# Both halves' routed experts on tiles of chosen tokens, and sliced first loads, in a one-core vision tower

### What is the reference?

```python
logits = xf @ Wr.T + expert_bias
rw = softmax(logits); topw, topi = top_k(rw, 2); topw = softmax(topw)
combine = sum(one_hot(topi, 8) * topw[..., None], axis=1)
shared = swiglu(xf, sW1, sW2, sW3)
h = silu(einsum('td,efd->etf', xf, eW1)) * einsum('td,efd->etf', xf, eW3)
eo = einsum('etf,edf->etd', h, eW2)
specialist = einsum('te,etd->td', combine, eo)
return X + shared + specialist
```

### What was edited?

The first half's routed experts take the same path of scatter, tiles and gather as the second half's; the dense units, the weight rows and their broadcast through DRAM go. Only the four shared units are left in each half. In the first half ScalarE takes the tiles' results out of PSUM, in the second VectorE does as before. The turned tiles 0 and 1 use other PSUM banks, and the wait for the norm (`drained`) stands behind the first tile's gate and up products. The first weights and images are loaded in four slices, and the first two product groups of the convolution run slice by slice; the second images are loaded ahead of the small tables.

```diff
+            for k in range(4):
+                load(w_conv[:, k, :], a["w_conv"][:, k, :], f"first_in{k}")
+                load(x_main[0][:, k, :], a["x_main"][0][:, k, :], f"first_in{k}")
+            load(w_convr[0:K_REST, :], a["w_convr"], "x_in0")
+            load(x_rest[0][0:K_REST, :], a["x_rest"][0], "x_in0")
+            load_x(1)
...
+            def conv_first():
+                for kk in range(4):
+                    pe.wait_ge(sem(f"first_in{kk}"), 32)
+                    for m in range(2):
+                        mm(ps[:, m, 0:CONV_N], w_conv[:, kk, m * P:(m + 1) * P], x_main[0][:, kk, :],
+                           start=(kk == 0), stop=False)
+                pe.wait_ge(sem("x_in0"), 32)
+                for m in range(2):
+                    mm(ps[:, m, 0:CONV_N], w_convr[0:K_REST, m * P:(m + 1) * P], x_rest[0][0:K_REST, :],
+                       start=False, stop=True).then_inc(sem("conv_ready"), 1)
...
+            def expert_tiles(s, drained, beside):
+                pe.wait_ge(sem("tiles_ready"), s + 1)
+                pe.wait_ge(sem("eh_ready"), 4 * s + 4)
+                turn_x(s, 0)
+                turn_x(s, 1)
                 w = {}
                 for j in range(SLOT_TILES + 2):
                     if j < SLOT_TILES:
                         w[j] = nc.tensor.value_load(tile_w[0:1, j:j + 1], min_val=0, max_val=(NEXP - 1) * EW)
+                        tile_gate_up(s, j, w[j])
+                    if j == 0:
+                        waits(drained)
                     if j >= 2:
+                        tile_down(s, j - 2, w[j - 2])
...
             router(0)
-            att0_qkv(1)
+            token_major(0)
+            att0_qkv(1, {3: lambda: slot_counts(0)})
             att0_gate(1)
             first_expert(0)
-            combine(0)
-            experts(0)
+            shared_expert(0)
+            expert_tiles(0, [("shared_used", 4)], {})
+            gather_experts(0)
             att0_channels(1)
             retention_stats(0)
...
+            for s in range(2):
+                scatter_tokens(s)
+                gather_tokens(s)
...
             router(0)
+            pick_weights()
             att, att_w = att0_scores(1), att0_weigh(1)
+            run(att, 3)
+            shared_expert(0, lambda n: run(att, (1, 1, 1, 4)[n]))
...
+            expert_tiles(0, {**{j: (lambda n=n: run(att, n)) for j, n in enumerate((2, 2, 2, 1, 1, 1, 1, 1, 1))},
+                             9: scores_done, 11: centre_v, 13: lambda: softmax_scale("att0", 1, 4),
+                             14: lambda: run(att_w, 3), 15: lambda: run(att_w, 2), 16: lambda: run(att_w, 2)})
+            scale_tokens(0)
             run(att_w)
             done("att0", 1)
+            add_experts(0)
             att0_gated(1)
```

More of the change, by code:

```diff
@@ L67 @@
 UNITS = [(c, NEXP, k) for c in range(2) for k in range(2)]
-UNITS += [(c, e, k) for c in range(2) for e in range(NEXP) for k in range(2)]
 NU = len(UNITS)
@@ L71 @@
 TOKENS = [(t, min(P, NH - t * P)) for t in range(5)]
-CHUNK_END = [max(n for n, u in enumerate(UNITS) if u[0] == c) for c in range(2)]
 def build(nc, a, out):
@@ L210, in build, with __init__, turn_bank @@
         pick = small[:, 440:450]
[L211 to L215, removed]
+        class Moe:
+            def __init__(self, s):
+                buf = qkv_of[s]
+                self.x_tok = buf[:, 0:5 * C]
+                self.y_tok = buf[:, 0:10 * C]
+                self.x_tile = [buf[:, 10 * C + n * C:11 * C + n * C] for n in range(XRING)]
+                self.x_cols = [buf[:, 14 * C + n * C:15 * C + n * C] for n in range(3)]
+                self.scaled = buf[:, 10 * C:15 * C]
+        moe_of = [Moe(0), Moe(1)]
+        def turn_bank(j):
+            return 4 + j if j < 2 else 0
         raw_f = [qkv_of[0][:, 0:2048], qkv_of[0][:, 2304:4352]]
@@ L354, in _ @@
             load(w_lq, a["la_wq"], "w_first_in")
-            for g in range(1, XRING):
+            for g in range(2, XRING):
                 load_x(g)
@@ L395, in _ @@
             load(wattn[:, 0:1024], a["l1_rot"], "w_l1_in")
[L396 to L418, removed]
+            for s in range(2):
+                base = SLOT_TILES * s
+                sp.wait_ge(sem("scattered"), 160 * s + 160)
+                for j in range(-6, SLOT_TILES + 3):
+                    n = j + 6
+                    if n < SLOT_TILES:
+                        after(sp, "x_turned", base + n - XRING + 1 if n >= XRING else 0)
+                        load(moe_of[s].x_tile[n % XRING], slots_x[n * P:(n + 1) * P, :], f"x_in{n % XRING}")
+                    if s == 1 and 0 <= j < 4:
+                        sp.wait_ge(sem("att2_gated"), 2)
+                        w, half = j // 2, slice(1024 * (j % 2), 1024 * (j % 2 + 1))
+                        load(raw_f[w][:, half], a[f"w{w + 1}"][:, half], "w_f_in")
+                    if j >= 3:
+                        n = j - 3
+                        sp.wait_ge(sem("y_tile"), base + n + 1)
+                        load(slots_y[n * P:(n + 1) * P, :], t_y[n % 2], f"y_out{n % 2}")
             for s in range(2):
@@ L454, in q_bias, with conv @@
                 last.then_inc(sem("w_products"), 1)
-            def conv(i, beside=None):
-                for g in range(2 * NCG):
+            def conv_first():
[8 more added lines that the diff above has]
+                       start=False, stop=True).then_inc(sem("conv_ready"), 1)
+            def conv(i, beside=None, first=0):
+                for g in range(first, 2 * NCG):
                     c, m = g // 2, g % 2
@@ L546, in norm_stats, with to_images @@
                     last.then_inc(sem("norm_stat"), 1)
-            def to_images(name, s, w, src, n, nt, banks, src_ready, drained=()):
+            def to_images(name, s, w, src, n, nt, banks, src_ready, drained=(), beside=None):
                 groups = (nt + 1) // 2
@@ L562, in to_images @@
                     last.then_inc(sem(name + "_ready"), 1)
+                    if beside and g in beside:
+                        beside[g]()
             spread = ident[:, :].rearrange("p (m r b) -> p r m b", m=2, r=2)
@@ L599, in class_stats @@
                 for k in range(2):
-                    last = mm(ps[:, 2, 0:2], avg[:, :], small[:, 2 * k:2 * k + 2], start=(k == 0), stop=(k == 1))
+                    last = mm(ps[:, 7, 0:2], avg[:, :], small[:, 2 * k:2 * k + 2], start=(k == 0), stop=(k == 1))
                 last.then_inc(sem("cls_products"), 1)
@@ L607, in class_query @@
                     for k in range(2):
-                        last = mm(ps[32 * q:32 * q + 32, 3, 0:QC], small[:, 16 + 64 * k:16 + 64 * k + 32],
+                        last = mm(ps[32 * q:32 * q + 32, 7, 0:QC], small[:, 16 + 64 * k:16 + 64 * k + 32],
                                   w_gq[:, k, q, :], start=(k == 0), stop=(k == 1))
@@ L632, in ln0_stats, with att0_qkv @@
                                                             ("kv_evac", NJ * 8 if s else NJ * 5)])
-            def att0_qkv(s):
+            def att0_qkv(s, beside=None):
                 to_images("qkv0", s, w_qkvg, xT, 256, T, X4, token_ready("ln0", s),
-                          [("w_attn_in", 48), norm("ln0", s, "out", 2)])
+                          [("w_attn_in", 48), norm("ln0", s, "out", 2)], beside)
             def att0_gate(s):
@@ L727, in router @@
                 last.then_inc(sem("logits_ready"), 1)
[L729 to L737, removed]
             def gate_and_up(s, n):
@@ L754, in first_expert @@
                     gate_and_up(s, n)
[L756 to L772, removed]
             def token_major(s):
@@ L812, in shared_expert, with turn_x, tile_gate_up, turn_h @@
                     last.then_inc(sem("edown"), 1)
-            def turn_x(j):
-                pe.wait_ge(sem(f"x_in{j % XRING}"), 32 * (ITERS * NCG // XRING) + 16 * (j // XRING + 1))
-                after(pe, "x_cols_ready", j)
+            def turn_x(s, j):
+                t_, base = moe_of[s], SLOT_TILES * s
+                pe.wait_ge(sem(f"x_in{j % XRING}"),
+                           32 * (ITERS * NCG // XRING) + 16 * (SLOT_TILES // XRING * s + j // XRING + 1))
+                after(pe, "x_cols_ready", base + j if j > 2 else 0)
                 for k in range(2):
-                    last = nc.tensor.transpose(ps[:, 0, k * P:(k + 1) * P], x_tile[j % XRING][:, k * P:(k + 1) * P],
-                                               ident[:, :])
+                    last = nc.tensor.transpose(ps[:, turn_bank(j), k * P:(k + 1) * P],
+                                               t_.x_tile[j % XRING][:, k * P:(k + 1) * P], ident[:, :])
                 last.then_inc(sem("x_turned"), 1)
-            def tile_gate_up(j, w):
-                pe.wait_ge(sem("x_cols_ready"), j + 1)
-                after(pe, "t_h_ready", j - 1)
+            def tile_gate_up(s, j, w):
+                t_, base = moe_of[s], SLOT_TILES * s
+                pe.wait_ge(sem("x_cols_ready"), base + j + 1)
```

(150 more changed lines are left out.)

96 lines of the change are left out of this document (32 added, 64 removed).

### What does the profiler show before the change?

How to read it: one execution, slowest core, us unless ns; L and a number is a source line. 1 busy time by engine, 2 the same in 40 slices (tenths; PEclk the granted TensorE clock), 3 DMA queues, 4 the chain that set the end, 5 groups by cost and what they waited for, 6 DMA issues and landing times. The chain is left out here.

```text
span 909.5 us, 13284 instructions
## 1 busy us (share of the span) xinstructions
PE 814.3 (90%) x5445; PEld 598.4 (66%) x5445; DVE 494.4 (54%) x844; ACT 275.0 (30%) x599; POOL 147.7 (16%) x152
## 2 busy tenths in 40 slices
PE   5999999999999899778798989897788799898788
PEld 3677676767667577667667868766566466756666
DVE  2233715453889989974716987864165345342320
ACT  0233233343433233244332121132234233123231
POOL 0225053140006314200001322200003100400000
PEclk9999999999999999789899999898877899999999
DMA  9812213120111200072102000000000241200000
GB/s 303 284 40 86 81 41 119 41 80 2 42 40 41 80 0 1 1 272 106 59 25 99 0 1 1 1 0 2 2 1 35 70 153 63 70 0 1 13 1 25
DMA packets 21077, 51.88 MB, mean 57 GB/s; under 512 B 3616, under 2 KB 12940, under 8 KB 20632
## 3 DMA queue, kind: packets, MB, share of 16 engines
q1 hardware_dynamic: 19352, 48.76, 15.4%
q0 software_dynamic: 1664, 2.27, 1.1%
HBM read 44.54 MB, written 6.44 MB: 56 GB/s over the span
## 5 line engine op out<-in xcount | busy, mean ns | idle before, releaser
L468 PE MATMUL ps<-arena 128*128 128x384 f32 x384 | 134.5, 494 | 10.3 <-DMA arena<-x_rest_dram 10.3
L495 PE MATMUL ps<-arena 128*128 128x257 f32 x576 | 130.9, 386 | 4.4 <-ACT arena L1159 3.4
L495 PEld LDWEIGHTS ps<-arena 128*128 128x128 f32 x576 | 109.4, 192 | 27.2 <-ACT arena L1159 8.8
L468 PEld LDWEIGHTS ps<-arena 128*128 128x128 f32 x384 | 73.7, 192 | 60.0 <-issue 12.6
L744 PE MATMUL ps<-yT,arena 128*128 128x272 f32 x320 | 82.7, 404 | 7.2 <-DVE arena L2266 6.3
L744 PEld LDWEIGHTS ps<-yT,arena 128*128 128x128 f32 x320 | 61.9, 196 | 22.2 <-issue 4.8
L1159 ACT ACTIVATE arena<-ps 128x514 f32<-128x514 f32 x72 | 43.0, 599 | 89.5 <-PE ps L495 84.1
L1558 POOL TENSOR_TENSOR arena<-arena 128x1152 f32<-128x1152 f32 x8 | 21.6, 2694 | 235.6 <-ACT arena L1145 235.6
L1144 ACT ACTIVATE arena<-ps 128x384 f32<-128x384 f32 x48 | 23.5, 489 | 116.5 <-PE ps L470 116.5
L1583 POOL TENSOR_TENSOR arena<-arena 128x272 f32<-128x272 f32 x32 | 26.9, 843 | 187.5 <-ACT arena L1380 181.2
L1674 DVE COPY arena<-arena 128x9 f32<-128x9 f32 x8 | 1.4, 172 | 78.4 <-PE ps L507 78.4
(11 more groups left out here) (341 smaller groups left out, 1377.4 us busy)
## 6 DMA issues: line engine op xcount, KB each, us to landing
arena<-x_main_dram SPq DMA_DIRECT2D x24, 768.0 KB
arena<-experts_dram SPq DMA_DIRECT2D x9, 768.0 KB, 11.2
arena<-x_rest_dram SPq DMA_DIRECT2D x24, 114.0 KB
arena<-weights_scratch SPq DMA_DIRECT2D x2, 1088.0 KB, 7.6
slots_x<-oT SPq DMA_DIRECT2D x1, 2048.0 KB, 13.6
arena<-slots_x SPq DMA_DIRECT2D x16, 128.0 KB
arena<-w_dram SPq DMA_DIRECT2D x4, 512.0 KB, 4.8
slots_y<-arena SPq DMA_DIRECT2D x16, 128.0 KB, 1.9
```

The costliest lines, as they stand in the source:

```text
L468: mm(ps[:, g % 2, 0:CONV_N], w_conv[:, kk, m * P:(m + 1) * P], x_main[r][:, kk, :], start=(kk == 0), stop=False)
L495: last = mm(ps[:, b + s, 0:KVN], patch_emb[:, kk, j * P:(j + 1) * P], w_kvc[:, kk, s, 0:KVN], start=(kk == 0), stop=(kk == 1))
```

### How long did it take before?

| what | value |
|---|---|
| time, median of 3 (lowest to highest) | 901.17 us (900.41 to 904.64) |
| the profiled execution, its time and its span | 911.45 us, 909.5 us |
| granted TensorE clock, mean | 0.946 |
| TensorE busy | 814.3 us (90%) |
| VectorE busy | 494.4 us (54%) |
| VectorE busy from 490 to 590 us (sum of five windows) | 81.8 us |
| ScalarE, GpSimd busy | 275.0 us, 147.7 us |

### What was expected?

TensorE, busy for 90% of the span, was taken to bound all three places of the change, with VectorE the second bound. 901.2 - 5 (start) - 12 (first half) - 3 (second half) = 881 us, range 868 to 893 us.

### Faster or slower?

Change in run time: -2.8%.

| | before | after |
|---|---|---|
| time, median of 4 | 902.14 us | 877.24 us |
| lowest to highest | 900.41 to 904.64 us | 876.74 to 878.64 us |
| the profiled execution, its time and its span | 911.45, 909.5 us | 877.12, 875.3 us |
| TensorE busy | 814.3 us (90%) | 774.9 us (89%) |
| VectorE busy | 494.4 us (54%) | 496.7 us (57%) |

The ratio of the times is 0.9724, with a 95% interval from 0.9697 to 0.9752: 24.9 us less. The profiled execution of before lies 9 us above its median and that of after on its median, so the two spans differ by 34.2 us. Where terms are weighed, the timed ratios decide; the traces tell where the time went.

A forecast was written before the change was run, and what follows sets the result against it.

The forecast's parts named there:

- The start: At the kernel's start, sliced loads and a first product consuming them fill about half of TensorE's 10.3 us wait: 5 us less.
- The first half's parts: First half's experts: 112 us of dense path become 96 us; with 4 us charged for VectorE, net 12 us less.
- 12 us of shared expert: First half's experts: four of the dense path's 36 units, the shared expert, remain on TensorE, about 12 us.
- 4 us before the first tile: First half: routing and scattering largely hide under query maps and shared expert; 4 us allowed ahead of the tiles.
- 53 us of tiles: First half: the routed work becomes 16 tiles, at the 53 us they cost the second half.
- a tail of 27 us: Behind the first half's last tile: uncovered gather issues, landing about 2 us, summing 6 us, lower clock 3 us; 27 us.
- 4 us for tiles that wait for VectorE: First half's tile loop: some 65 us of the other half's attention on VectorE must interleave with the tiles; 4 us charged.
- What ends the stage: End of the first half's expert stage: the uncovered gather forms the 27 us tail; VectorE is only a 4 us charge.
- The second half: Second half's tiles start ahead of the third norm's drain; two gate-and-up products fit in there: 3 us less.

### Why was the prediction right, and where its steps were not?

The time fell by 24.9 us to 877.24 us, and the forecast was 20 us and 881 us. The main cause of the gain is that the first half's 32 dense expert units, each some 2.7 us of TensorE or 88 us together, became 16 tiles of about 3.4 us, 53.8 us together; a tail of 28.6 us, in which TensorE mostly stands still, takes much of it back. In the traces, from the first shared unit to the turning of the other half's attention, the stage went from 112.4 us to 94.3 us. Timed as the last step of the change, it was worth 12.4 us, give or take 5.

**The start.** Predicted: half of a 10.3 us wait, 5 us. Measured with the sliced start alone: ratio 0.9941 (0.9907 to 0.9975), 5.3 us, give or take 3; the waits fell from 10.3 to 5.4 us, and to 6.4 us in the whole change. The term is right within what was measured.

**The first half's parts.** Predicted: 12 us of shared expert, 4 us before the first tile, 53 us of tiles, a tail of 27 us, and 4 us for tiles that wait for VectorE, 100 us; timed, 12 us less. Measured in the trace of after: 11.9 us (472.3 to 484.2), no wait before the first tile, 53.8 us of tiles (484.2 to 538.0), 28.6 us of tail (538.0 to 566.55), 94.3 us. The 4 us before the first tile did not exist: the ten scatters began at 462.5 us, 10 us ahead of the shared expert. Nor did VectorE hold up the tiles: TensorE waited 0.2 us for it in the loop, and 2.2 us for ScalarE. The timed size, 12.4 us, fits the forecast; the trace has 18 us.

**What ends the stage: this step failed.** The prediction built the tail from the gather (issues, landing, sum, low clock) and put VectorE beside the tiles as a small charge. The gather's chain came in at 25.3 us, counted from the last tile's end; it is hidden. VectorE's attention of the other half ends 3 us later and releases the next stage. With the ten gathers left out the kernel took 879.69 us, ratio 0.9716 against 0.9724: no gain, where a gather that set the end would have given 15 to 18 us. With five attention steps left out (about 14 us of VectorE) it took 870.52 us and the stage was 3.9 us shorter. With both left out it took 862.77 us, ratio 0.9533, and the stage was 13.8 us shorter. The same attention cut in the kernel before was worth 2.3 us, 4.7 us at most. So the change put two chains of nearly equal length, VectorE's being the longer, in the place of TensorE's products. These had nearly set the end before: without the five steps the dense stage was only 3.8 us shorter in the trace. This was foreseeable: VectorE was busy for 81.8 of the 100 us from 490 to 590 us, about 65 of them attention, which no tile makes shorter. That the tail's sum was right is luck: the two chains happen to end 3 us apart.

**The second half.** Predicted: 3 us, for the tiles that no longer wait for the norm. Measured on top of the start, with the second half's new order: 7.2 us, with about 5 us either way. The traces bear out 3.8 us at the tiles' start. The prediction left out a line of the diff, the slot counts (small products that number the tokens' places) moved ahead of the group norm's variance products. In the traces of the kernels without and with this order it gave 2.7 us up to the first shared unit. None of it is a shorter wait, which sums to 2.8 us in both; the products ran faster, the four of the variance at nearly twice the pace. In the trace of the whole change they took 3.27 us again and the stretch 11.7 us as in the old order, so this gain is not in every execution.

The clock beside it: while those four products ran, the granted clock was 0.50 with the start alone (681.8 to 685.3 us) and 1.00 with the new order (685.1 to 687.0 us), and they took 3.54 and 1.86 us, the two levels of 1.2 and 2.4 GHz. The Trainium skill, page "TensorE: Matmul & The Clock Gate", section "What's actually happening", says that the clock passes either half or all of its pulses by how busy TensorE has been; these two rows agree on the two levels. The slow ones came behind 2.78 us of standing still, the fast ones behind waits of 1.09 and 0.19 us. But in the trace of the whole change the clock was down before the counts, so the order of the products does not decide it alone.

**Not settled.** The traces put the first half's gain at 18 to 19 us and the timed ratios at 12.4 us, give or take 5. The stage took 112.4, 113.5 and 113.5 us in the kernel before, with the start alone and with the start and the new order, against 94.3 us after the change and 94.9 us without the gathers. The profiled executions of the three lay 9, 1 and 5 us above their medians, and the stage was as long in each, so this does not explain the distance. The steps were timed beside a kernel before with a median of 907.77 us, the whole change beside one of 902.14 us; what of the distance comes from that was not separated.

### What carries over to other kernels?

When matrix work that shaded another engine's work is shortened, add up that other engine's whole chain to the point where the next stage needs it; it is the new lower bound, however well it interleaves. A long wait in the list is not a cost if another chain ends behind it: look for what releases the next instruction after it. And read every moved line of a diff, and add up the waits around it: here a wait that was filled came back in pieces of the same sum, and what was gained was the clock, in three traces of five.

### What did the runs show of the hardware?

In the kernel with the start alone the second half's first tile, after 3.3 us of standing still, had its four gate-and-up products in 3.21 us at a granted clock of 0.61; the next tile's took 1.88 us at 1.00. Where the norm's wait was moved behind the first tile's gate and up, its products took 1.98 us at once, at 1.00, though they too came behind a wait of 2.2 us.

The ten gathers of the first half took 14.0 us from the first issue to the end of the last, those of the second half in the kernel before 12.5 us. Three of them took 1.40 to 1.65 us in place of 0.95; each of the three began while VectorE multiplied two tensors of SBUF, the one at 550.82 us beside the multiplication at 550.60 us (1.02 us). The Trainium skill, page "SBUF — State Buffer", section "SBUF: two separate sides", tells of a port pair that GpSimd shares with VectorE instructions that have two inputs in SBUF, where the GpSimd instruction reads SBUF. An issue reads its row numbers in SBUF (`slot_of`), and the rows are in line with it. So is the kernel with five attention steps left out, which has no multiplication beside that issue (GpSimd's timeline):

```profile
545.75 1.40 POOL L1585 DMA_INDIRECT arena<-slots_y,slot_of  x1 [0.30 <-issue]
...
547.46 1.65 POOL L1585 DMA_INDIRECT arena<-slots_y,slot_of  x1 [0.30 <-issue]
...
551.91 0.95 POOL L1585 DMA_INDIRECT arena<-slots_y,slot_of  x1 [0.30 <-issue]
```

The eighth issue now took 0.95 us in place of 1.62, and the fourth and fifth, which still began beside a multiplication, took 1.40 and 1.65 us as before. Not every overlap cost: in the kernel after, the last issue (553.93 us, 0.91 us) began in the last 0.2 us of a multiplication and was not longer.
